# Expert products with 192 input features contracted as 128 + 64 instead of 96 + 96

**Profiler page.** The page is one execution under the profiler, slowest core; times in us unless marked ns, Lnnn a source line. Parts: engine busy times, 40 slices in busy tenths (PEclk is TensorE's granted clock), DMA queues, the critical chain, the costliest instruction groups (busy, mean ns, idle before and its releaser), DMA issues.

```text
span 391.2 us, 6681 instructions
## 1 busy us (share of the span) xinstructions
PE 313.6 (80%) x2194; PEld 262.2 (67%) x2195; DVE 151.4 (39%) x466; ACT 75.7 (19%) x209; POOL 161.2 (41%) x184
## 2 busy tenths in 40 slices
PE   0291988887748999999998999998327999999950
PEld 0130455566717999999946877885214999999940
DVE  2137345557370111111131777655483222222215
ACT  1000000001242333333502332340210111111100
POOL 5777770102026244332234365534205566555220
PEclk9999999898556999999999999998557999999995
DMA  7500108991128965550030000000015856566217
GB/s 187 120 5 5 6 4 302 407 285 44 40 75 208 217 176 161 165 152 22 22 101 0 3 12 10 12 23 21 12 40 136 215 183 181 178 179 180 70 44 230
DMA packets 21826, 43.32 MB, mean 111 GB/s; under 512 B 5876, under 2 KB 13992, under 8 KB 21800
## 3 DMA queue, kind: packets, MB, share of 16 engines
q1 hardware_dynamic: 13992, 32.64, 28.1%
q0 software_dynamic: 5024, 8.07, 8.2%
q10 hardware_dynamic: 2784, 2.28, 2.0%
HBM read 36.87 MB, written 6.10 MB: 110 GB/s over the span
## 4 chain that ended last, share of the span: by engine, by line
PE 67%; POOL 12%; DVE 11%; issue 5%; DMA 4%; SPq 0%; ACT 0%; DVEq 0%; POOLq 0%
PE ps L615 62%; POOL w_space L537 8%; PE ps L618 4%; POOL w_space L522 2%; DMA w2a<-y_rows 1%; DVE ohr L1517 1%; DMA xg<-xn_rows,gid 1%; POOL rstd L571 1%; POOL rstd L528 1%; DVE stats L1409 1%; DVE xn L1296 1%; DMA w_space<-in_x,idx 1%; DMA y_rows<-ys,did 1%; POOL w_space L518 1%; DVE H L1405 1%
## 5 line engine op out<-in xcount | busy, mean ns | idle before, releaser
L615 PE MATMUL ps<-xgT,w_space 96*128 96x128 f32 x728 | 90.4, 280 | 2.2 <-DVE xgT L1584 2.2
L615 PEld LDWEIGHTS ps<-xgT,w_space 96*128 96x128 f32 x728 | 88.5, 196 | 3.6 <-DVE xgT L1584 3.6
L562 POOL DMA_INDIRECT y_rows<-ys,did x38 | 37.4, 984 | 66.5 <-DVE ys L1593 40.8
L554 POOL DMA_INDIRECT xg<-xn_rows,gid x38 | 36.7, 967 | 53.4 <-DVE did L1537 29.3
L1584 DVE COPY xgT<-ps 96x256 f32<-96x256 f32 x38 | 16.0, 420 | 71.0 <-PE ps L618 71.0
L537 POOL DMA_INDIRECT w_space<-in_x,idx x32 | 31.1, 970 | 9.5 <-issue 9.5
L528 POOL TENSOR_TENSOR rstd<-var_eps,mhalf 128x1 f32<-128x1 f32 (+1 forms) x28 | 16.6, 594 | 42.8 <-DVE var_eps L1291 42.6
L615 PE MATMUL ps<-w2b,hT 128*128 x184 | 33.5, 326 | 0.0
L1092 ACT ACTIVATE hT<-ps,b1a 128x128 f32<-128x128 f32 x90 | 24.9, 376 | 42.4 <-PE ps L615 42.4
L615 PE MATMUL ps<-w2a,hT 128*128 x180 | 31.8, 327 | 0.0
L615 PEld LDWEIGHTS ps<-w2b,hT 128*128 128x128 f32 x184 | 29.3, 190 | 0.0
(11 more groups left out here) (188 smaller groups left out, 407.7 us busy)
## 6 DMA issues: line engine op xcount, KB each, us to landing
w_space<-in_w1b SPq DMA_DIRECT2D x23, 384.0 KB, 3.6
w_space<-in_w1a SPq DMA_DIRECT2D x15, 576.0 KB, 4.6
w2a<-in_w2a SPq DMA_DIRECT2D x8, 576.0 KB, 8.0
w2b<-in_w2b SPq DMA_DIRECT2D x8, 384.0 KB, 12.9
xn_rows<-xn SPq DMA_DIRECT2D x16, 96.0 KB, 1.6
region<-bn_rows ACTq DMA_DIRECT2D x2, 384.0 KB, 4.0
b2a<-in_b2a SPq DMA_DIRECT2D x1, 768.0 KB, 15.3
w2a<-y_rows SPq DMA_DIRECT2D x4, 192.0 KB, 4.4
```

The source lines that it names most:

```text
L554: pool.indirect_dma_start(out=xg[:, s % XB, :], out_offset=None, in_=xn_rows[k], in_offset=bass.IndirectOffsetOnAxis(gid[k][:, s:s + 1], 0 ...
L562: pool.indirect_dma_start(out=y_rows[k], out_offset=bass.IndirectOffsetOnAxis(did[k][:, j:j + 1], 0), in_=ys[:, j % 2, :], in_offset=None) ...
L615: return nc.tensor.matmul(o, l, r, start=start, stop=stop)
```

**Old kernel.**

| what | before |
|---|---|
| time, median of 3 runs | 393.62 us (390.98 to 399.6) |
| the profiled execution, its time / its span | 393.05 us / 391.2 us |
| TensorE matmul busy | 313.6 us (80%) |
| TensorE weight load busy | 262.2 us (67%) |
| VectorE / ScalarE / GpSimd busy | 151.4 / 75.7 / 161.2 us |
| share of the chain that ended last | TensorE 67%, GpSimd 12%, VectorE 11% |
| transfers of `w1a`, x15 / of `w1b`, x23 | 576 KB, 4.6 us / 384 KB, 3.6 us to landing |

**Computes.**

```python
# L0 ffn: D = 192, F = 768, E = 8, one expert of each token
h = gelu(einsum('td,edf->etf', xt, W1) + b1[:, None, :])
y = einsum('etf,efd->etd', h, W2) + b2[:, None, :]
out = take_along_axis(y, routes[None, :, None], axis=0)[0] * prob_max[:, None]

# L1 ffn: H = 192, I = 512, E = 8, two experts of each token;
# w1 is (E, I, H), w2 is (E, H, I), activation silu
...
```

**Change tried.** Features 0 to 127 are contracted by one matmul of 128 rows per output block. Features 128 to 191 of two blocks h = 0 and 1 are contracted by two matmuls of 64 rows, one with weights and features in partitions 0 to 63, the other in 64 to 127, into two PSUM banks. The weights are packed accordingly by the host (the same bytes, in 128 partitions instead of 96). One tile's transposed rows are copied by three instructions instead of one, since the last 64 features are needed in both halves. The transposes take features 0 to 127 and 64 to 191. ScalarE reads the blocks from the new banks.

```diff
-        w1buf = w1_space[0:DH, 0:WB * 2 * F0].rearrange("p (b n) -> p b n", b=WB)
+        w1buf = w1_space[:, 0:WB * 3 * F0 // 2].rearrange("p (b n) -> p b n", b=WB)
...
-        xgT = sb("xgT", [DH, 2, 2, P])
+        xgT = sb("xgT", [P, 2, 2, P])
...
-                    sp.dma_start(w1buf[0:DH, b, 0:2 * F], a[("w1a", "w1b")[k]][bass.ds(e * DH, DH), :]
+                    sp.dma_start(w1buf[:, b, 0:3 * F // 2], a[("w1a", "w1b")[k]][bass.ds(e * P, P), :]
...
-                    for c in range(2):
-                        last = tr(bank(6 * (b % 2), DH, P, c * P), xg[:, b, c * DH:(c + 1) * DH], ident)
+                    tr(bank(6 * (b % 2), P, P), xg[:, b, 0:P], ident)
+                    last = tr(bank(6 * (b % 2), P, P, P), xg[:, b, D - P:D], ident)
...
-                    for f in range(C):
-                        for c in range(2):
-                            last = mm(bank(2 + 2 * (b % 2) + f * NH // C, P, P, f % (C // NH) * P),
-                                      w1buf[0:DH, b, c * F + f * P:c * F + (f + 1) * P], xgT[0:DH, b % 2, c, :],
-                                      c == 0, c == 1)
+                    for f in range(C // 2):
+                        for h in range(2):
+                            mm(bank(2 + 2 * (b % 2) + h, P, P, f * P), w1buf[:, b, (2 * f + h) * P:(2 * f + h + 1) * P],
+                               xgT[:, b % 2, 0, :], True, False)
+                        for h in range(2):
+                            half = slice(h * (D - P), (h + 1) * (D - P))
+                            last = mm(bank(2 + 2 * (b % 2) + h, P, P, f * P), w1buf[half, b, F + f * P:F + (f + 1) * P],
+                                      xgT[half, b % 2, 1, :], False, True)
...
-                    act.activation(hT[:, b, 0:F // P, :].rearrange("p (h c) n -> p h (c n)", h=NH),
-                                   ps[:, 2 + 2 * b:2 + 2 * b + NH, 0:W], fn).then_inc(m["act"], 1)
+                    act.activation(hT[:, b, 0:F // P, :].rearrange("p (c h) n -> p h c n", h=2),
+                                   ps[:, 2 + 2 * b:4 + 2 * b, 0:W].rearrange("p h (c n) -> p h c n", n=P), fn).then_inc(m["act"], 1)
...
-                    v.tensor_copy(xgT[0:DH, b, :, :], bank(6 * b, DH, 2 * P).rearrange("p (c n) -> p c n", c=2)
-                                  ).then_inc(m["xgT"], 1)
+                    v.tensor_copy(xgT[:, b, 0, :], bank(6 * b, P, P))
+                    v.tensor_copy(xgT[D - P:P, b, 1, :], ps[D - P:P, 6 * b, P:2 * P])
+                    v.tensor_copy(xgT[0:D - P, b, 1, :], ps[D - P:P, 6 * b, P:2 * P]).then_inc(m["xgT"], 1)
```

More of the change, by code:

```diff
@@ L847, in mlp @@
                 C = F // P
-                NH = (2, 1)[k]
                 def xt(s, b, quarter):
                     pe.wait_ge(m[f"rows{b}"], (quarter + 1) * 16)
-                    for c in range(2):
-                        last = tr(bank(6 * (b % 2), DH, P, c * P), xg[:, b, c * DH:(c + 1) * DH], ident)
+                    tr(bank(6 * (b % 2), P, P), xg[:, b, 0:P], ident)
+                    last = tr(bank(6 * (b % 2), P, P, P), xg[:, b, D - P:D], ident)
                     last.then_inc(m["xt"], 1)
@@ L1080, in mlp @@
                 m = ffn[k]
-                n, F, NH = ((NT0, F0, 2), (NT1, F1, 1))[k]
-                W = F // NH
+                n, F = ((NT0, F0), (NT1, F1))[k]
+                W = F // 2
                 def one(s, b, prior):
@@ L1092, in one @@
                             last = act.activation(hT[:, b, f, :],
-                                                  ps[:, 2 + 2 * b + f * NH // (F // P), f % (F // P // NH) * P:
-                                                     (f % (F // P // NH) + 1) * P],
+                                                  bank(2 + 2 * b + f % 2, P, P, f // 2 * P),
                                                   fn, bias=b1a[:, bass.ds(e * (F // P) + f, 1)])
@@ L1757, in layouts, with packed @@
     r["wr"] = halves(i["L1_ffn_router_w"].T)
-    r["w1a"] = c(i["L0_ffn_W1"].reshape(E, 2, DH, F0).transpose(0, 2, 1, 3).reshape(E * DH, 2 * F0))
+    def packed(w):
+        F = w.shape[2]
+        rest = w[:, P:].reshape(E, D - P, F // (2 * P), 2, P).transpose(0, 3, 1, 2, 4).reshape(E, P, F // 2)
+        return c(np.concatenate([w[:, :P], rest], 2).reshape(E * P, -1))
+    r["w1a"] = packed(i["L0_ffn_W1"])
     r["b1a"] = c(i["L0_ffn_b1"].reshape(E * F0 // P, P).T)
@@ L1762, in layouts @@
     r["b2a"] = c(i["L0_ffn_b2"].reshape(-1))
-    r["w1b"] = c(i["L1_ffn_w1"].transpose(0, 2, 1).reshape(E, 2, DH, F1).transpose(0, 2, 1, 3).reshape(E * DH, 2 * F1))
+    r["w1b"] = packed(i["L1_ffn_w1"].transpose(0, 2, 1))
     r["w2b"] = c(i["L1_ffn_w2"].transpose(0, 2, 1).reshape(E, F1 // P, P, D).transpose(2, 0, 1, 3))
```

**Predicted.** The prediction took TensorE to set the pace in both expert stages. It summed -22 us (halves side by side), +18 (division changes) and +1 (copies) to about -3 us, forecasting 390 us, range 379 to 402.

**After the run.** The edit cost 5.3% of the run time.

| | before | after |
|---|---|---|
| time, median of 4 runs | 392.58 us (390.98 to 399.6) | 412.61 us (411.81 to 413.69) |
| ratio to before | | 1.0526, 95% interval 1.0469 to 1.0583 |
| the profiled execution, its time / its span | 393.05 / 391.2 us | 412.16 / 410.2 us |
| TensorE matmul busy | 313.6 us | 329.1 us |
| TensorE weight load busy | 262.2 us | 256.2 us |

What follows compares the result with a forecast made beforehand.

Steps and rivals of the forecast that it cites:

- What bounds the kernel: Both expert stages: TensorE sets the pace, the second stage taking 3.30 us per tile.
- The saving of 22 us from two halves at once: Expert stages: four half-row records take the time of two, 0.24 us; 91 pairs give back 22 us.
- The price of a change: Expert stages: each switch of the array's division costs 0.07 to 0.12 us, two per pair, 18 us in all.
- The copies: Second expert stage: three copies to xgT take some 0.85 us instead of 0.42, adding 1 to 2 us of waiting.
- The strongest way to the other side: Expert stages: half-row records partly run in order, four taking three slots; half the saving lost, about 402 us; no separate chance.

**Why the prediction was wrong.**

It forecast 390 us, a small gain, and the kernel takes 412.61. **The main cause is the time that TensorE loses whenever the division of its array changes between 128 rows and two halves of 64 rows: with 76 of the 182 changes taken out, and the same products, the kernel took 396.26 us instead of 412.61, and with none of them, though nothing ran side by side then, 394.42.** A pair below is two blocks of 128 outputs, whose last 64 features go into the two halves; a tile of the first stage has three pairs, one of the second two, and all tiles have 91.

| kernel | changes per tile, first / second stage | us per tile, first stage | us per tile, second stage |
|---|---|---|---|
| before | 0 / 0 | 4.85 | 3.31 |
| after | 6 / 4 | 5.31 | 3.65 |
| every second pair begins with its halves | 4 / 2 | 4.92 | 3.30 |
| last 64 features on all 128 rows | 0 / 0 | 4.85 | 3.35 |
| both halves in the same 64 rows | 6 / 4 | 5.96 | 4.09 |

Matmuls of 96 and of 128 rows or columns count as one division: in the kernel before, two transposes (128*96) begin at 317.66 and the next product (128*128) at 317.88, 0.11 us a record without a gap.

Point by point:

- **What bounds the kernel: right.** The prediction held that TensorE sets the pace of both expert stages. Each step of `up`, transposes and `down` in the table is time of TensorE, and 14.7 of the 20.0 us show there (15 x 0.46 + 23 x 0.34).
- **The saving of 22 us from two halves at once: right.** When both halves were put into the same rows, a tile took 0.65 us (three pairs) or 0.44 us (two pairs) longer than after the change, 0.22 us a pair; 91 pairs give 20 us. The Trainium skill, "TensorEngine Tiling (Array Packing)", Tiling Modes, says that different tiles of the array load weights and multiply in parallel. The trace agrees: two half-row records together are over in 0.38 us.
- **The price of a change: the step that failed.** The prediction put 0.07 to 0.12 us on a change of the division, two changes a pair, and reckoned 91 x 2 x 0.1 = 18 us. Steps with and without changes give, for the kernel after the change against the one with the last 64 features on all 128 rows, (5.31 - 4.85 + 3 x 0.22) / 6 = 0.19 us and (3.65 - 3.35 + 2 x 0.22) / 4 = 0.185 us. So 182 changes cost about 34 us, and -20 + 34 + 1 = +15 us. The sign turned on this one term, sized at a little over half of what it measured.
- **Why it was mis-sized.** The 0.1 came from the second attention of before, in two ways too small. A record of 128 columns was counted as 0.122 us, which left little over for the change; records in a row start 0.11 apart, and by that the two rows read leave 0.14 and 0.12 us instead of 0.12 and 0.07. And the weights behind those changes are 64 and 32 columns wide, the ones here 128. The timeline of before in narrow windows, at those changes:

```profile
255.74 0.28 PE L615 MATMUL ps<-region 128*128 128x128 f32 x1
255.95 0.30 PE L615 MATMUL ps<-w_space,region 128*32 128x128 f32 x1
...
255.94 0.11 PEld L615 LDWEIGHTS ps<-w_space,region 128*32 128x32 f32 x1
...
256.52 0.32 PE L615 MATMUL ps<-region 64*64 64x128 f32 x1
```

  From the last full-row matmul to the next weight load it is 0.20 us there, as in the kernel after the change (318.26 to 318.47). But the load of 32 columns has 0.11 us on record, where the 128 columns of the expert stages have 0.18, and after a change a load lies open: the first matmul behind it lasts 0.30 us with 32 columns, 0.32 with 64 and 0.38 with 128, where 0.27 to 0.28 is usual. Of the 0.19 us some 0.1 is thus the wait until the last matmul has run out (0.20 against the usual 0.11), and the rest the open load. A change to weights of 128 columns was also among the rows read (12 records in 1.13 us), but was used for the overlap alone, and a merged row begins only behind the wait.
- The Trainium skill, "TensorEngine Tiling (Array Packing)", Tiling Modes, says that a change of tiling mode drains the engine; the 0.20 us agree. By the Trainium skill, "TensorE: Matmul & The Clock Gate", LDWEIGHTS, a load's time goes by the columns of the weights and not by their rows; the trace agrees: 64 rows of 128 columns take 0.18 us and 128 rows of as many 0.19, but 128 rows of 32 columns 0.11.
- **The copies: right in size, in part for another reason.** The prediction had one copy of the transposed rows become three of 0.85 us in all, with 1 to 2 us of waiting for them in the second stage. Three copies of 0.29 us end some 0.9 us after the first begins, and with all products on 128 rows the second stage takes 1 us longer than before. About half of this 1 us is in every fourth tile (3.44 us instead of 3.31), where the next load begins only 0.23 us after the last copy; what holds it there the profile does not show.
- **The strongest way to the other side was another one than named.** It was that the halves run in turn, for 402 us. They don't; with both halves in the same rows, and so in turn, the kernel takes 439.04 us. The way that came true, a dearer change, was not weighed: the range was built around 0.1 us.
- **What the sum still lacks.** Steps give 15 x 0.46 + 23 x 0.34 = 14.7 of the 20.0 us. About 3 more lie at the entry to the first expert stage. From the start of the first `up` to that of the fourth it is 139.82 - 120.71 = 19.1 us in the kernel after the change and 133.55 - 119.14 = 14.4 before, where 3 x 0.46 = 1.4 would do. TensorE's granted clock by stretches of 3 us (1.00 is 2.4 GHz, 0.50 is 1.2) shows half clock there from 123 up to 135 us:

| us | before | after | every second pair turned | all on 128 rows | both halves in the same rows |
|---|---|---|---|---|---|
| 117 to 120 | 0.50 | 0.82 | 0.50 | 0.50 | 0.98 |
| 120 to 123 | 0.50 | 0.75 | 0.50 | 0.50 | 0.50 |
| 123 to 126 | 0.69 | 0.50 | 0.50 | 0.50 | 0.50 |
| 126 to 129 | 1.00 | 0.50 | 0.83 | 0.70 | 0.50 |
| 129 to 132 | 1.00 | 0.50 | 1.00 | 1.00 | 0.50 |
| 132 to 135 | 1.00 | 0.50 | 1.00 | 1.00 | 0.50 |
| 135 to 138 | 1.00 | 0.98 | 1.00 | 1.00 | 0.67 |

  The two kernels with six changes a tile are the last at full clock, but they are also the two whose clock had been up around the start of the stage and fell again. Whether the many changes hold it down stays open; it is one execution of each. Of the rest, 1.6 us lie ahead of the first `up` (120.71 instead of 119.14); with the other three kernels it begins anywhere from 119.26 to 122.59, so this is put down to scatter.

**What to carry to other kernels.**

Two half-row products at once gave 0.22 us per pair of float32 matmuls with 128 columns, and each change of the array's division cost 0.19 us, so one way there and back wants at least two pairs (0.44 against 0.37 us): sort the products by division, for instance by turning the order of every second pair, before counting on a gain. With the two pairs of a second-stage tile sorted so, a tile took 3.30 us, against 3.35 with everything on 128 rows and 3.31 before: the gain was no more than the copies cost. Read the price of a change from records of the same weight width, from the start of the last record before it to the second one after it (318.26 to 318.68 us here, 0.42 where two records in a row take 0.22), not from the sum of a merged row. When a small net gain is the difference of two large terms (22 and 18 us here), the range must carry the error of the less certain one.

**What the runs showed of the hardware that was not expected.**

- A change of the division has two parts. One is about 0.1 us of waiting, the same before weights of 32 and of 128 columns: the next matmul and its load begin 0.20 and 0.21 us after the last matmul's start, where matmuls in a row start 0.11 apart. The other is the load, which then lies open and lengthens the first matmul by 0.02 us for 32 columns, 0.05 for 64 and 0.10 for 128.
- A float32 matmul is two records one after the other, and still both records of one half run beside those of the other half: two in 0.38 us, and the next two from 318.68 on. The program calls for the first half's matmul and then for the second's; that did not put them in line.
- The halved product of 64 rows by itself saves nothing: with both halves in the same rows, a pair took 0.22 us more than side by side.
